# Linear attention between two expert layers on one core: a second buffer pair for the split queries and keys, and another order of projections and state transposition

### What is the reference?

```python
qkv = x @ Wqkv.T + bqkv            # x is layer-normalised; q, k, v in 16 heads of 8
def step(carry, inp):              # chunks of 128 tokens, two in a sequence of 256
    kv_state, k_state = carry
    qp = relu(einsum('bhtd,hdm->bhtm', q_ch, proj))
    kp = relu(einsum('bhtd,hdm->bhtm', k_ch, proj))
    aw = einsum('bhtm,bhsm->bhts', qp, kp) * mask
    ctx = einsum('bhtm,bhmd->bhtd', qp, kv_state) + einsum('bhts,bhsd->bhtd', aw, v_ch)
    norm = einsum('bhtm,bhm->bht', qp, k_state) + aw.sum(-1)
    out = ctx / (norm + DELTA)[..., None]
    return (kv_state + einsum('bhtm,bhtd->bhmd', kp, v_ch), k_state + kp.sum(2)), out
x = x + out @ Wout.T + bout
```

### What was edited?

A second pair of parts, `qk_high_odd` and `qk_low_odd`, takes the odd tiles, and the copies into `qk_stack` read the pair of their tile. The high part's wait for the copies is now for those of the tile before the last. On TensorE both projections of step 0 come before the transposition of the state. On ScalarE the high part of the first projection is written before the state is copied. ScalarE's loop over tiles has two tiles in its body.

```diff
+        qk_odd = [sb("qk_high_odd", [P, 2, T], F32R), sb("qk_low_odd", [P, 2, T], F32R)]
+        qk_part = [qk_even, qk_odd]
...
                 for c in range(COPIES):
                     sp.dma_start(qk_stack[c:P:COPIES, :, g, :].bitcast(F32),
-                                 qk_part[c % 2][g * HG * D:(g + 1) * HG * D, :, :].bitcast(F32)).then_inc(stacked[g], 16)
+                                 qk_part[i % 2][c % 2][g * HG * D:(g + 1) * HG * D, :, :].bitcast(F32)).then_inc(stacked[g], 16)
...
-            def qk_high(i, a, src=X_BANK):
+            def qk_high(i, a, par, src=X_BANK, first=False):
                 act.wait_ge(qk_psum, 2 * i + a + 1)
-                if not (isinstance(i, int) and i == 0):
+                if not first:
                     for g in range(GROUPS):
-                        act.wait_ge(stacked[g], 16 * COPIES * i)
-                nc.scalar.activation(qk_part[0][:, a, :], src[:, :], ACT.Identity,
+                        act.wait_ge(stacked[g], 16 * COPIES * (i - 1))
+                nc.scalar.activation(qk_part[par][0][:, a, :], src[:, :], ACT.Identity,
                                      bias=bqk_sb[:, a:a + 1]).then_inc(qk_high_ready, 1)
...
                     if g == 0:
                         keys_kept(i, 0, first)
-                        if not first:
-                            state_kept(i - 1, 1, JOB_BANK, first=second)
...
                     if g == 0 and not (first or last):
-                        qk_high(i + 1, 0, C_BANK)
+                        qk_high(i + 1, 0, 1 - par, C_BANK)
+                    if g == 0 and not first:
+                        state_kept(i - 1, 1, JOB_BANK, first=second)
...
-            with act.Fori(2, NT - 2) as i:
-                attn_body(i, (i + 3) % NT)
+            with act.Fori(2, NT - 2, 2) as i:
+                attn_body(i, 0, (i + 3) % NT)
+                attn_body(i + 1, 1, (i + 4) % NT)
...
                     qk_projected(i + 1, 0, C_BANK)
-                    if not first:
-                        state_transposed(i - 1, 1, JOB_BANK)
                     pe.wait_ge(xnTh_step, i + NT + 2)
                     qk_projected(i + 1, 1)
-                if g == 0 and last:
+                if g == 0 and not first:
                     state_transposed(i - 1, 1, JOB_BANK)
```

More of the change, by code:

```diff
@@ L208, in macaron_kernel @@
         w2l = [sb("w2l_clean", [P, FC, P], F32R), sb("w2l_perturbed", [P, FC, P], F32R)]
-        qk_part = [sb("qk_high", [P, 2, T], F32R), sb("qk_low", [P, 2, T], F32R)]
+        qk_even = [sb("qk_high_even", [P, 2, T], F32R), sb("qk_low_even", [P, 2, T], F32R)]
         qk_stack = sb("qk_stack", [P, 2, GROUPS, T], F32R)
@@ L591, in perturbed_body @@
                 if to_last == 1:
-                    qk_high(0, 1)
+                    qk_high(0, 1, 0, first=True)
                 if to_last == 0:
@@ L603, in perturbed_body @@
                 if to_last == 2:
-                    qk_high(0, 0)
+                    qk_high(0, 0, 0, first=True)
             def features(i, g, first):
@@ L663, in rows_copied, with attn_body @@
                 nc.scalar.copy(high[:, :], X_BANK[:, :]).then_inc(xnTh_step, 1)
-            def attn_body(i, after, first=False, second=False, before_last=False, last=False):
+            def attn_body(i, par, after, first=False, second=False, before_last=False, last=False):
                 for g in range(GROUPS):
@@ L680, in attn_body @@
                     if g == 0 and not (first or last):
-                        qk_high(i + 1, 1)
+                        qk_high(i + 1, 1, 1 - par, first=first)
                     if last and g == 3:
@@ L690, in attn_body @@
                     if g == 0 and first:
-                        qk_high(i + 1, 0, C_BANK)
-                        qk_high(i + 1, 1)
+                        qk_high(i + 1, 0, 1 - par, C_BANK, first=True)
+                        qk_high(i + 1, 1, 1 - par, first=first)
                     if g == 0 and not first:
@@ L719, in _ @@
             features(0, 0, True)
-            attn_body(0, 3, first=True)
-            attn_body(1, 4, second=True)
-            with act.Fori(2, NT - 2) as i:
-                attn_body(i, (i + 3) % NT)
-            attn_body(NT - 2, None, before_last=True)
-            attn_body(NT - 1, None, last=True)
+            attn_body(0, 0, 3, first=True)
+            attn_body(1, 1, 4, second=True)
+            with act.Fori(2, NT - 2, 2) as i:
+                attn_body(i, 0, (i + 3) % NT)
+                attn_body(i + 1, 1, (i + 4) % NT)
+            attn_body(NT - 2, 0, None, before_last=True)
+            attn_body(NT - 1, 1, None, last=True)
             ffn_body(NT, 2 * NT, first=True)
@@ L1152, in perturbed_body @@
                 if to_last == 1:
-                    qk_low(0, 0)
+                    qk_low(0, 0, 0)
                     normalise(NT + 1, 1)
@@ L1168, in perturbed_body @@
                 if to_last == 1:
-                    qk_low(0, 1)
+                    qk_low(0, 1, 0)
                 if to_last == 0:
@@ L1261, in attn_finished, with qk_low @@
                 V.tensor_tensor(xt, src[:, :].rearrange("p (s c) -> p s c", s=SUB), xt, ALU.add).then_inc(attn_added, 1)
-            def qk_low(i, a, src=X_BANK):
+            def qk_low(i, a, par, src=X_BANK):
                 dve.wait_ge(qk_high_ready, 2 * i + a + 1)
-                V.scalar_tensor_tensor(out=qk_part[1][:, a, :], in0=src[:, :], scalar=bqk_sb[:, a:a + 1],
-                                       in1=qk_part[0][:, a, :].bitcast(F32), op0=ALU.add,
+                high, low = qk_part[par]
+                V.scalar_tensor_tensor(out=low[:, a, :], in0=src[:, :], scalar=bqk_sb[:, a:a + 1],
+                                       in1=high[:, a, :].bitcast(F32), op0=ALU.add,
                                        op1=ALU.subtract).then_inc(qk_low_ready, 1)
@@ L1291, in attn_body @@
                     if g == 0 and not (first or last):
-                        qk_low(i + 1, 0, C_BANK)
+                        qk_low(i + 1, 0, 1 - par, C_BANK)
                     if g == 2 and not last:
@@ L1304, in attn_body @@
                     if g == 0 and first:
-                        qk_low(i + 1, 0, C_BANK)
+                        qk_low(i + 1, 0, 1 - par, C_BANK)
                     if g == 0 and not last:
-                        qk_low(i + 1, 1)
+                        qk_low(i + 1, 1, 1 - par)
                     if g == 2 and not (before_last or last):
```

### What does the profiler show before the change?

The page is one execution under the profiler, slowest core; times in us unless marked ns, Lnnn a source line. Parts: engine busy times, 40 slices in busy tenths (PEclk is TensorE's granted clock), DMA queues, the critical chain, the costliest instruction groups (busy, mean ns, idle before and its releaser), DMA issues.

```text
span 863.5 us, 26368 instructions
## 1 busy us (share of the span) xinstructions
PE 827.8 (96%) x9200; PEld 628.9 (73%) x9200; DVE 661.1 (77%) x1940; ACT 565.8 (66%) x1073; POOL 366.1 (42%) x475
## 2 busy tenths in 40 slices
PE   5999999999999899999999999999999999999997
PEld 3565665566665788888878888888877777777775
DVE  6788888855466877777777777777769888888785
ACT  3666666655555765566566656666547888888895
POOL 5433444720001112422212222222137989898894
PEclk9999999999999999999999999999999999999999
DMA  9100000000004445444454454444410000000000
GB/s 239 25 2 2 1 1 2 13 0 0 0 0 98 100 116 126 124 123 121 105 122 116 114 125 123 118 118 113 117 54 13 13 24 24 12 24 12 24 24 25
DMA packets 50917, 54.29 MB, mean 63 GB/s; under 512 B 12112, under 2 KB 30032, under 8 KB 50832
## 3 DMA queue, kind: packets, MB, share of 16 engines
q1 hardware_dynamic: 49536, 53.04, 24.0%
q10 hardware_dynamic: 1296, 0.01, 0.1%
HBM read 9.52 MB, written 4.69 MB: 16 GB/s over the span
## 4 chain that ended last, share of the span: by engine, by line
PE 74%; DVE 8%; ACT 6%; issue 4%; SPq 4%; DMA 2%; POOL 1%; DVEq 0%; POOLq 0%; ACTq 0%
PE bank L1708 9%; PE bank L1476 7%; PE bank L1524 6%; PE bank L1725 6%; PE bank L1429 4%; PE bank L1431 4%; PE bank L1430 4%; PE bank L1658 3%; PE bank L1588 3%; SPq L427 3%; PE bank L1590 3%; PE bank L1589 3%; PE bank L1424 2%; PE bank L1468 2%; PE bank L1437 2%
## 5 line engine op out<-in xcount | busy, mean ns | idle before, releaser
L1708 PEld LDWEIGHTS bank<-qf,kf 64*128 64x128 f32 x2048 | 129.4, 187 | 18.1 <-ACT qf L618 9.9
L1708 PE MATMUL bank<-qf,kf 64*128 64x128 f32 x2048 | 133.7, 276 | 8.6 <-DVE kf L1282 4.0
L780 POOL TENSOR_TENSOR var_eps<-mean_var,eps_tile 128x4 f32<-128x4 f32 x48 | 14.9, 311 | 190.6 <-DVE mean_var L984 190.6
L806 POOL TENSOR_TENSOR ez<-two,z 128x32 f32<-128x32 f32 x16 | 93.4, 5839 | 1.9 <-DVE z L1199 1.2
L1232 DVE TENSOR_TENSOR aw_odd<-bank,causal 128x512 f32<-128x512 f32 x128 | 79.8, 684 | 13.3 <-PE bank L1708 13.2
L522 ACT CAST qk_stack<-qf 128x512 fp32r<-128x512 f32 x126 | 78.1, 620 | 2.5
L1182 DVE TENSOR_TENSOR qk_stack<-qf,qk_stack 128x512 fp32r<-128x512 f32 x94 | 64.1, 695 | 20.2 <-ACT qk_stack L522 19.0
L825 POOL TENSOR_TENSOR anTl<-xnT,anTh 128x512 fp32r<-128x512 f32 x14 | 18.0, 1284 | 137.8 <-ACT anTh L663 137.8
L658 ACT ACTIVATE ctxT<-bank,delta_col 128x512 f32<-128x512 f32 x32 | 22.0, 688 | 77.5 <-PE bank L1732 70.1
L839 POOL TENSOR_TENSOR ctxnT<-ctxv,rden 128x512 f32<-128x512 f32 x15 | 19.3, 1285 | 119.8 <-DMA rden<-inverse_sums 119.8
L618 ACT ACTIVATE qf<-bank 128x512 f32<-128x512 f32 x128 | 69.4, 601 | 0.0
(11 more groups left out here) (257 smaller groups left out, 2316.1 us busy)
## 6 DMA issues: line engine op xcount, KB each, us to landing
qk_stack<-qk_high SPq DMA_DIRECT2D x128, 128.0 KB, 2.7
qk_stack<-qk_low SPq DMA_DIRECT2D x128, 128.0 KB, 2.7
ctxv<-ctxT SPq DMA_DIRECT2D x32, 128.0 KB
out_x<-x_all SPq DMA_DIRECT2D x16, 256.0 KB, 2.3
rden<-inverse_sums SPq DMA_DIRECT2D x30, 128.0 KB
x_all<-in_L_attn_x SPq DMA_DIRECT2D x7, 512.0 KB, 7.1
x_all<-in_L_attn_x SPq DMA_DIRECT2D x2, 256.0 KB, 5.0
w_clean<-in_L_ffn_W SPq DMA_DIRECT2D x2, 256.0 KB, 4.5
```

Source lines behind the costliest of these rows:

```text
L806: nc.gpsimd.tensor_tensor(ez[:, :, :], two[:, :, :], z[:, :, :], ALU.pow).then_inc(ez_ready, 1)
L1708: last = mm(DIAG_BANK[b][e][:, at:at + P], k[rows, cols], q[rows, cols], start=True, stop=True)
```

### How long did it take before?

| | |
|---|---|
| median of the runs | 868.37 us |
| the profiled execution, its own time | 865.24 us |
| its span in the trace | 863.5 us |
| granted TensorE clock, mean | 0.998 of full speed |
| PE, DVE, ACT, POOL busy | 96%, 77%, 66%, 42% of the span |
| PE busy from 476.0 to 498.6 us, one tile of attention | 22.18 of 22.60 us |
| DVE, ACT busy there | 17.68 us, 14.05 us |
| share of the chain of waits: PE, DVE, ACT, SyncE's DMA queue | 74%, 8%, 6%, 4% |
| wait of PE's loads for state_rows, 330 to 600 us | 6.3 us in 12 times |

### What did the forecast say?

TensorE was taken to set the attention's pace, at 22.6 us a tile with two holes in step 0. Saving 0.35 us in each of 14 tiles gives 4.9 us: 868.4 - 4.9 = 863.5 us, range 860.5 to 868.0.

### What happened to the run time?

Run time went down by 1.5%.

| | median, us | span of the profiled execution, us |
|---|---|---|
| before | 867.60 (4 runs, 865.58 to 870.12) | 863.5 |
| after | 854.81 (4 runs, 854.61 to 855.71) | 854.0 |

The ratio of after to before is 0.9853, 95% interval 0.9825 to 0.9881: 12.8 us faster. On another chip, with more runs, it is 855.19 against 866.25 us, ratio 0.9875 (0.9849 to 0.9901). The profiled execution of before was one of the quicker ones, so its trace explains 9.5 us of the gain. After the last state-row copy of the attention both traces go on alike: that copy starts at 636.75 us before and at 627.26 us after, so all of the 9.5 us was won before that point; at the first such copy, at 287.7 us, the two agree within 0.03 us.

What follows compares the result with a forecast made beforehand.

Steps and rivals of the forecast that it cites:

- The wait for copies into the stack is met in steady tiles and gives little: High part's wait for stack copies: already met in steady tiles, so relaxing it gains little; no separate size given.
- 0.35 us a tile: Attention tiles with both projections and a transposition: likeliest gain 0.35 us (0.3 to 0.45) in each of 14, 4.9 us.
- 0.45 us for what that moves forward: Step 0: high part starts at 482.11 instead of 482.57, so low part and key features move ahead by 0.45 us.
- The hole of 0.31 us in the scores: TensorE, step 0: stands 0.31 us before the second half of the scores because VectorE copies the key features late.
- The change puts the second projection into the first hole: TensorE, step 0: second projection fills the 0.55 us wait for late state rows before the transposition's loads.
- The first half of the scores starts no sooner than now: Step 0: first half needs the state copy's bank, now ending near 483.2; starts no sooner, but isn't what ends last.
- The price feared for the other side: Later state copy makes first-half scores the chain's end: 0.2 us lost in 14 tiles, 871.2 us; slower by over 0.5%: 0.07.

### Why was the prediction wrong?

The prediction was 863.5 us, a gain of 4.9 us, from 0.35 us in each of 14 tiles, in a range of 860.5 to 868.0. Measured were 854.8 us and a gain of 12.8 us, below the range. The direction was right, and so was the mechanism in the usual tile: high part, low part and key features move ahead, and the scores with them. Two sizes were too small: what one tile gives, and the wait for the copies, which was put at nearly nothing.

**Main cause of the outcome.** ScalarE writes the first high part of the next tile's projections sooner, and the second buffer pair lets it. Pair and ScalarE's new order (high part before state copy) together, with TensorE's old order (transposition between the two projections), took 857.2 us against 866.2 us, 9.0 us less; run beside the whole change on another chip it won 9.8 us where that won 11.1. Neither pair nor orders are enough alone: the pair with both old orders took 863.0 us (3.1 us won), both new orders with one pair 864.1 us (2.1 us won). Added up these give 5.2 us, against 11.1 to 12.8 us for the whole change. The rest is the interplay. ScalarE's new order with one pair, without TensorE's, was not run.

**The step that failed: "The wait for copies into the stack is met in steady tiles and gives little".** It had two faults. First, that wait made two of 11 tiles of the profiled execution before 23.7 and 23.9 us long instead of 22.6. With the pair alone all are 22.54 to 22.60 us long, and that kernel was 3.1 us faster. Second, its slack was read at the old start of the high part. Before, in the tile read, the last copy was issued at 479.16 us, 3.4 us before the high part's start at 482.57, and a copy takes 2.7 us to land: 0.7 us of slack. The new order moves the high part forward by 0.55 us, and in the shorter tile the last copy is issued 0.25 us later against the matmuls (0.05 us ahead of those of the key tokens instead of 0.30), which together uses that slack up. In the kernel after the high part of a steady tile starts at 475.79, 2.6 us after the issue at 473.18, so that with a landing at the median the old wait would already have held it up by 0.1 us. With the new orders and one pair ScalarE waited eight times for copies, 8.8 us in all, instead of twice, 2.2 us.

**The term that was mis-sized: 0.35 us a tile.** It was 0.58 us (22.60 to 22.02). The forecast let the high part start when the key rows are done and named 0.45 us for what that moves forward, then took less. Counted from the start of the key tokens' matmuls (479.46 us before, 473.23 us after), the high part moved from 3.11 to 2.56 us and VectorE's key features from 4.50 to 3.94, so 0.55 us for both: the high part begins at 475.79, 0.10 us before the key rows end at 475.89, and not behind them. The hole of 0.31 us in the scores was no bound either. It is read between matmuls whose ends are modelled; with the hole closed (pair and ScalarE's new order, TensorE's old one) the stretch from the first scores to the first matmul that uses them took 1.92 us instead of 2.45, 0.53 us less. Nothing later in the tile took any of it back. As an estimate, 14 x 0.58 = 8.1 us, and 3.1 us for the late copies that the pair alone took away, make 11.2 us. Over 11 tiles in the middle of the attention, 251.2 us before and 243.1 us after, the usual gain is 11 x 0.58 = 6.4 us of 8.1; the rest is the two long tiles of before less a few lengthened ones of after.

**"The change puts the second projection into the first hole"**, the one of 0.55 us in which TensorE waits for the state rows before the transposition, is true and worth little. With the pair and TensorE's new order but ScalarE's old one the hole of 0.54 us was closed and the kernel took 867.7 us, 4.6 us more than with the pair alone, because the later transposition delays the high part while ScalarE still copies the state first. With ScalarE's new order as well, TensorE's gave 1.3 us (855.2 against 856.5 us, side by side), and as the ranges of the two overlap, it is not shown that it gave anything. The scores of the kernel after still wait for VectorE's key features: 2.31 us for 32 matmuls, where they take 2.00 with TensorE's old order. So most of what the first hole gave back is lost there again.

**"The first half of the scores starts no sooner than now"** was off as well. It waits for the state copy, and it starts 3.61 us after the key tokens' matmuls instead of 3.97. That counts for little: with TensorE's old order it stays at 3.97 us and the tile is 0.07 us longer. The price feared for the other side, the state copy as the new end of the chain, came to a wait of some 0.2 us in each tile (2.8 us in 12 times from 330 to 600 us), less than what was won ahead of it.

**What the profiled execution didn't hold.** Its spans differ by 9.5 us, the medians by 12.8 and, on another chip, 11.1 us. The execution profiled before took 865.24 us, 2.4 us under its median. What fills this difference isn't shown in a trace of a slow execution. Further late copies may: with the pair alone the runs spread over 3.2 us (861.32 to 864.53, 8 runs) and before over 5.3 us (863.94 to 869.21, 23 runs). But the pair with TensorE's new order spread over 5.5 us in 10 runs, so the spread doesn't settle it. TensorE's clock is the other candidate. Of the 23 executions of before, the 7 with a mean granted clock of 0.996 or 0.997 have a median of 868.4 us and the 16 others 865.8; the traced one had 0.998, and the four of the kernel after 0.998 or 0.999. How many such falls follow late copies stays open. One in the trace of the pair alone did not: it came in a hole of 1.75 us at the start of the attention that the trace of before has too, without a fall, and in which TensorE waited for ScalarE and not for a copy.

What makes some copies land after 4 us instead of 2.7, and some issues take 1.2 to 1.8 us instead of 0.6, stays open. Late landings are seen in the traces of before and of both new orders with one pair, where ScalarE waited for them; long issues are in every profile read for them, some 20 in each attention.

### What carries over to other kernels?

Before an instruction is moved forward, look at all it waits for, not at the one that came last: a wait with 0.7 us of slack costs nothing in most tiles of the trace of before and binds once the instruction has moved by about as much. With TensorE, which sets the pace, busy 96% of the time, neither of the two late landings was made up later, so a buffer whose release hangs on a DMA wants room for the slowest landing, not for the median one. And a hole on the busiest engine isn't to be filled by pushing back what others wait for: here that alone cost 4.6 us.

### What did the runs show of the hardware?

- Copies of 128 KB land 2.7 us after their issue in the median; three of them took 3.97, 4.27 (both before) and 4.29 us (one pair, both new orders). The Trainium skill, DMA: Bandwidth & Descriptors, section "Anatomy of one DMA — SWDGE (gpsimd) path", gives a fixed cost of about 2.0 us and a part that grows with the bytes, fitted on another issuing path; its formula makes about 2.3 us of such a copy, an estimate that is 0.4 us under the median here and says nothing of the late ones.
- TensorE's clock fell after a short hole. With one pair and the new orders TensorE's matmuls stood idle for 1.76 us before 346.29 us, and the granted clock, 1.00 from 330 to 347 us, was 0.50 from 348 to 351 us, the lower level, 1.2 GHz. The 32 score matmuls took 2.96 us where they take 2.0, and that tile 25.75 us where its neighbour took 21.97: 3.8 us for a wait of 1.93 us. The two waits of 1.1 and 1.2 us in the kernel before, which left TensorE idle for 1.44 and 1.53 us, did not do that; its granted clock was 1.00 there.
- The same hole doesn't always do the same to the clock. At the start of the attention TensorE stood for 1.75 us in the profile of before (until 276.99 us) and in that of the pair alone (until 276.82). Before, the clock stayed at 1.00; with the pair alone it was 0.58 from 276 to 280 us, and the first copy of the state rows came 1.3 us later (289.02 instead of 287.71). The stretch before, then with the pair alone:

```profile
276.00:280.00 4.00, 3.02 (x22) 2.40 (x24) 1.04 (x4) 2.42 (x5) 0.00 (x0) 1.00 0.50 112
```

```profile
276.00:280.00 4.00, 3.18 (x10) 2.68 (x10) 0.47 (x2) 1.85 (x4) 0.00 (x0) 0.58 0.53 113
```
